# Row normalisation between two layers and the second layer's weight setup, put into one block with 64 chunks of four rows

## What was changed

The separate normalisation block of layer 0 is deleted, and its work is put into the setup block of layer 1. `gm` and `gs` are allocated outside both layers, and handed to both. The chunks are four rows instead of eight, 64 instead of 32, in straight code instead of a hardware loop, with four input buffers and three output buffers instead of two and two; these are views of the scan's tiles `hc` and `hst`, and the zeros for the border are a view of `yT`. On the sync queue the 22 loads of weights are issued first, then the two border rows, then the 64 loads of rows. VectorE first does what the setup needs ahead of the transposes, then normalises one chunk after each copy of a transposed tile (38 of them), and then the other 26 chunks. ScalarE issues the 64 stores after the exponential.

```diff
--- before.py
+++ after.py
@@ -42,8 +42,7 @@
         lw = sb("lw", [P, 1])
         lb = sb("lb", [P, 1])
         eps0 = sb("eps0", [P, 1])
-        gm = sb("gm", [P, 1])
-        gs = sb("gs", [P, 1])
+        gm, gs = T["gm"], T["gs"]
         held0 = sb("held0", [P, 1])
         held1 = sb("held1", [P, 10])
         mean_w = sb("mean_w", [P, P])
@@ -656,62 +655,6 @@
                     dve.wait_ge(s_f, 5)
 
 
-        with ExitStack() as c:
-            RN = 8
-            NC = N // RN
-            xa = c.enter_context(nc.sbuf_tensor("xa", [P, 2, RN, N], F32))
-            xb = c.enter_context(nc.sbuf_tensor("xb", [P, 2, RN, N + 2], F32))
-            z = c.enter_context(nc.sbuf_tensor("z", [P, N + 2], F32))
-            s_i = c.enter_context(nc.semaphore("s_iN"))
-            s_x = [c.enter_context(nc.semaphore(f"s_xN{h}")) for h in range(2)]
-            s_n = c.enter_context(nc.semaphore("s_nN"))
-            s_o = [c.enter_context(nc.semaphore(f"s_oN{h}")) for h in range(2)]
-            s_z = c.enter_context(nc.semaphore("s_zN"))
-
-            def chunks(eng, step):
-                step(0, 0)
-                step(1, 1)
-                with eng.Fori(1, NC // 2) as i:
-                    step(2 * i, 0)
-                    step(2 * i + 1, 1)
-
-            with nc.Block() as block:
-                @block.sync
-                def _(sp):
-                    sp.wait_ge(s_i, 1)
-                    for edge in (0, N + 1):
-                        sp.dma_start(T["xgp"][:, edge], z[:]).then_inc(s_z, 16)
-
-                    def step(k, h):
-                        wait(sp, s_n, k - 1)
-                        sp.dma_start(xa[:, h], T["x1T"][:, bass.ds(RN * k, RN), :]).then_inc(s_x[h], 16)
-                    chunks(sp, step)
-                    sp.wait_ge(s_z, 32)
-
-                @block.scalar
-                def _(act):
-                    def step(k, h):
-                        act.wait_ge(s_n, k + 1)
-                        act.dma_start(T["xgp"][:, bass.ds(RN * k + 1, RN), :], xb[:, h]).then_inc(s_o[h], 16)
-                    chunks(act, step)
-                    for h in range(2):
-                        act.wait_ge(s_o[h], 8 * NC)
-
-                @block.vector
-                def _(dve):
-                    nc.vector.memset(z[:], 0.0)
-                    nc.vector.memset(xb[:], 0.0).then_inc(s_i, 1)
-                    dve.wait_ge(s_i, 1)
-
-                    def step(k, h):
-                        dve.wait_ge(s_x[h], turns(k, h, 1))
-                        wait(dve, s_o[h], turns(k, h))
-                        nc.vector.tensor_scalar(xb[:, h, :, 1:N + 1], xa[:, h], gm[:], gs[:], ALU.subtract, ALU.mult).then_inc(s_n, 1)
-                    chunks(dve, step)
-
-
-
-
 def layer1(nc, T, H, W):
 
 
@@ -843,6 +786,19 @@
             s_tp = c2.enter_context(nc.semaphore("s_tp1"))
             s_cp = c2.enter_context(nc.semaphore("s_cp1"))
             s_a = c2.enter_context(nc.semaphore("s_a1"))
+
+
+            RN, NA, NO = 4, 4, 3
+            NC = H // RN
+            gm, gs = T["gm"], T["gs"]
+            xa = hc.rearrange("p a b -> p (a b)")[:, 0:NA * RN * W].rearrange("p (k r n) -> p k r n", k=NA, r=RN)
+            xb = hst.rearrange("p a b -> p (a b)")[:, 256:256 + NO * RN * (W + 2)].rearrange("p (k r n) -> p k r n", k=NO, r=RN)
+            z = yT.rearrange("p a b -> p (a b)")[:, 0:W + 2]
+            s_rows = [c2.enter_context(nc.semaphore(f"s_rows{h}")) for h in range(NA)]
+            s_put = [c2.enter_context(nc.semaphore(f"s_put{h}")) for h in range(NO)]
+            s_norm = c2.enter_context(nc.semaphore("s_norm"))
+            s_blank = c2.enter_context(nc.semaphore("s_blank"))
+            s_edge = c2.enter_context(nc.semaphore("s_edge"))
             with nc.Block() as block:
                 @block.sync
                 def _(sp):
@@ -869,12 +825,27 @@
                     for k in range(4):
                         for f in range(2):
                             sp.dma_start(dpw[:, k, f, 96:104], T["dt_projs_w"][k, f * P:(f + 1) * P, :]).then_inc(s_ld2, 16)
+                    sp.wait_ge(s_blank, 1)
+                    for edge in (0, H + 1):
+                        sp.dma_start(T["xgp"][:, edge], z).then_inc(s_edge, 16)
+                    for k in range(NC):
+                        wait(sp, s_norm, k - NA + 1)
+                        sp.dma_start(xa[:, k % NA], T["x1T"][:, RN * k:RN * k + RN, :]).then_inc(s_rows[k % NA], 16)
                     sp.wait_ge(s_ld, 16 * 14)
                     sp.wait_ge(s_ld2, 16 * 8)
+                    sp.wait_ge(s_edge, 32)
 
                 @block.vector
                 def _(dve):
+                    def norm(k):
+                        dve.wait_ge(s_rows[k % NA], 16 * (k // NA + 1))
+                        wait(dve, s_put[k % NO], 16 * (k // NO))
+                        if k == 0:
+                            dve.wait_ge(s_blank, 1)
+                        nc.vector.tensor_scalar(xb[:, k % NO, :, 1:W + 1], xa[:, k % NA], gm[:], gs[:], ALU.subtract, ALU.mult).then_inc(s_norm, 1)
                     nc.vector.memset(dpw, 0.0).then_inc(s_zero, 1)
+                    nc.vector.memset(z, 0.0)
+                    nc.vector.memset(xb, 0.0).then_inc(s_blank, 1)
                     nc.vector.memset(wx[:], 0.0).then_inc(s_v, 1)
                     nc.vector.memset(zeros[:], 0.0)
                     nc.vector.memset(xdbl[:], 0.0)
@@ -905,10 +876,12 @@
                     for n in range(18):
                         dve.wait_ge(s_tp, n + 1)
                         nc.vector.tensor_copy(wcf[:, n], misc[:, 0:P]).then_inc(s_cp, 1)
+                        norm(n)
                     n = 18
                     for f in range(2):
                         dve.wait_ge(s_tp, n + 1)
                         nc.vector.tensor_copy(wz[:, f], misc[:, 0:P]).then_inc(s_cp, 1)
+                        norm(n)
                         n += 1
                     for k in range(4):
                         for f in range(2):
@@ -917,21 +890,31 @@
                                 nc.vector.tensor_copy(wx[:, k, f, r:r + NST], misc[:, 8 + NST:8 + 2 * NST])
                             nc.vector.tensor_copy(wx[:, k, f, 16:32], misc[:, 8:8 + NST])
                             nc.vector.tensor_copy(wx[:, k, f, 96:104], misc[:, 0:8]).then_inc(s_cp, 1)
+                            norm(n)
                             n += 1
                     for k in range(4):
                         for f in range(2):
                             dve.wait_ge(s_tp, n + 1)
                             nc.vector.tensor_copy(wdt[:, k, f], misc[0:104, 0:P]).then_inc(s_cp, 1)
+                            norm(n)
                             n += 1
                     for f in range(2):
                         dve.wait_ge(s_tp, n + 1)
                         nc.vector.tensor_copy(wo[:, f], misc[:, 0:P]).then_inc(s_cp, 1)
+                        norm(n)
                         n += 1
+                    for k in range(n, NC):
+                        norm(k)
 
                 @block.scalar
                 def _(act):
                     act.wait_ge(s_ld, 16 * 14)
                     nc.scalar.activation(a4[:], a4[:], ACT.Exp).then_inc(s_a, 1)
+                    for k in range(NC):
+                        act.wait_ge(s_norm, k + 1)
+                        act.dma_start(T["xgp"][:, RN * k + 1:RN * k + 1 + RN, :], xb[:, k % NO]).then_inc(s_put[k % NO], 16)
+                    for h in range(NO):
+                        act.wait_ge(s_put[h], 16 * len(range(h, NC, NO)))
 
                 @block.tensor
                 def _(pe):
@@ -1755,8 +1738,10 @@
     first = {name[len("L0_conv_"):]: ap for name, ap in given.items() if name.startswith("L0_conv_")}
     second = {name[len("L1_conv_"):]: ap for name, ap in given.items() if name.startswith("L1_conv_")}
     consts = {name: given[name] for name in ("ident", "group", "pfwd", "pbwd", "selc")}
-    layer0(nc, {**first, **consts, "l0_ln_w": first["ln_w"], "l0_ln_b": first["ln_b"], "x": given["x"], "x1T": x1T, "xgp": xgp}, N)
-    layer1(nc, {**second, **consts, "x1T": x1T, "xgp": xgp, "out": out}, N, N)
+    with ExitStack() as ctx:
+        gm, gs = (ctx.enter_context(nc.sbuf_tensor(name, [P, 1], F32)) for name in ("gm", "gs"))
+        layer0(nc, {**first, **consts, "gm": gm, "gs": gs, "l0_ln_w": first["ln_w"], "l0_ln_b": first["ln_b"], "x": given["x"], "x1T": x1T, "xgp": xgp}, N)
+        layer1(nc, {**second, **consts, "gm": gm, "gs": gs, "x1T": x1T, "xgp": xgp, "out": out}, N, N)
 
 
 def kernel(**inputs):
```

## What the kernel has to compute

```python
def _gn(v, G=32, eps=1e-5):
    B_, H_, W_, C_ = v.shape
    g = v.reshape(B_, H_, W_, G, C_ // G)
    m = jnp.mean(g, axis=(1, 2, 4), keepdims=True)
    s = jnp.var(g, axis=(1, 2, 4), keepdims=True)
    return ((g - m) / jnp.sqrt(s + eps)).reshape(v.shape)

# layer 0: triangle attention with pair bias and a sigmoid gate
x = x + _L0_conv_ref(_gn(x), ...)
# layer 1: in_proj, 3x3 depthwise conv, SiLU, four-direction selective scan over
# 8x8 windows (16 states), layer norm, gate, out_proj
x = x + _L1_conv_ref(_gn(x), ...)
```

## Baseline

| | before |
|---|---|
| median of 3 runs | 27016.82 us (27005.35 to 27026.43) |
| profiled execution, its own time | 27017.94 us |
| profiled span | 27016.1 us |
| busy share of the span, VectorE / ScalarE / GpSimd / TensorE | 92% / 88% / 86% / 80% |
| chunks of rows, VectorE (line 709) | 32, 1346 ns each |
| bytes moved in all | 2865.47 MB, 106 GB/s over the span |

### Profiler output for the unedited kernel

The page is one execution under the profiler, slowest core; times in us unless marked ns, Lnnn a source line. Parts: engine busy times, 40 slices in busy tenths (PEclk is TensorE's granted clock), DMA queues, the critical chain, the costliest instruction groups (busy, mean ns, idle before and its releaser), DMA issues.

```text
span 27016.1 us, 494797 instructions
## 1 busy us (share of the span) xinstructions
PE 21747.3 (80%) x144686; PEld 16542.5 (61%) x144686; DVE 24925.4 (92%) x23231; ACT 23842.3 (88%) x49162; POOL 23352.2 (86%) x10372
## 2 busy tenths in 40 slices
PE   5997688888888888888888888888888888888887
PEld 1775466666666666666666666666666666666666
DVE  6776799999999999999999999999999999999999
ACT  5886789999998999989899998999999999999998
POOL 4000799999999999999999999999999999999999
PEclk8998899999999999999999999999999999999999
DMA  4113333333333333333333333333333333333333
GB/s 159 53 53 116 113 109 106 107 109 106 107 107 108 106 109 107 105 109 107 107 107 108 107 107 108 107 107 108 107 108 108 107 109 106 108 108 107 107 110 96
DMA packets 2188707, 2865.47 MB, mean 106 GB/s; under 512 B 695003, under 2 KB 964859, under 8 KB 2177787
## 3 DMA queue, kind: packets, MB, share of 16 engines
q1 hardware_dynamic: 2181978, 2803.33, 33.8%
q10 hardware_dynamic: 4608, 33.82, 0.3%
HBM read 2667.01 MB, written 169.74 MB: 105 GB/s over the span
## 4 chain that ended last, share of the span: by engine, by line
ACT 34%; PE 24%; issue 16%; DVE 11%; POOL 3%; ACTq 1%; DVEq 0%; POOLq 0%
DVE hst L1593 10%; ACT dAs L1460 9%; PE yps L1298 8%; ACT dbT L1482 8%; ACT dA L1460 6%; PE dbx L1283 5%; PE misc L1199 5%; PE misc L1218 2%; ACT vab L1415 2%; POOL hc L1670 1%; PE misc L1235 1%; DVE hc L1601 1%; ACT dbx L1460 1%; POOL dbu L1656 1%; PE cps L1260 1%
## 5 line engine op out<-in xcount | busy, mean ns | idle before, releaser
L1656 POOL TENSOR_TENSOR dbu<-dtu,bb 128x1024 f32<-128x1024 f32 x4096 | 9707.4, 2377 | 1030.0 <-DVE hst L1593 1019.6
L1593 DVE TENSOR_TENSOR_SCAN hst<-dA,dbu 128x1024 f32<-128x1024 f32 x4096 | 9338.3, 2280 | 539.0 <-ACT dA L1460 463.2
L1670 POOL TENSOR_TENSOR hc<-hst,cc 128x1024 f32<-128x1024 f32 x4096 | 9743.8, 2379 | 3.4 <-DVE hst L1593 3.4
L1298 PE MATMUL yps<-ident,hc 128*128 128x128 f32 x65536 | 8866.9, 281 | 329.9 <-POOL hc L1670 302.0
L1298 PEld LDWEIGHTS yps<-ident,hc 128*128 128x128 f32 x65536 | 7889.3, 146 | 1457.6 <-issue 868.9
L1593 DVE TENSOR_TENSOR_SCAN hst<-dAs,dbx 128x1024 f32<-128x1024 f32 x3584 | 8110.4, 2263 | 86.2 <-ACT dAs L1460 71.8
L1283 PE MATMUL dbx<-ident,dbT 128*128 128x128 f32 x28672 | 4077.1, 288 | 3114.0 <-DVE hst L1593 2605.3
L1482 ACT ACTIVATE dbT<-dtuT,bT 128x256 f32<-128x256 f32 x14336 | 6124.4, 495 | 18.2
L1283 PEld LDWEIGHTS dbx<-ident,dbT 128*128 128x128 f32 x28672 | 3326.6, 146 | 4449.5 <-DVE hst L1593 3191.0
L1460 ACT ACTIVATE dA<-dtv,aneg 128x508 f32<-128x508 f32 x8192 | 5289.4, 678 | 392.3 <-DVE hst L1593 387.1
L1460 ACT ACTIVATE dAs<-dtv,aneg 128x508 f32<-128x508 f32 x7168 | 4740.7, 710 | 308.0 <-DVE hst L1593 308.0
(11 more groups left out here) (188 smaller groups left out, 24975.3 us busy)
## 6 DMA issues: line engine op xcount, KB each, us to landing
bb<-l_bscr SPq DMA_DIRECT2D x1024, 1024.0 KB, 5.7
cc<-l_bscr SPq DMA_DIRECT2D x1024, 1024.0 KB, 5.5
bx<-l_bscr SPq DMA_DIRECT2D x1024, 256.0 KB, 6.1
xg<-xgp SPq DMA_DIRECT2D x512, 85.0 KB, 2.3
xgp<-xb ACTq DMA_DIRECT2D x32, 1032.0 KB, 9.7
xt<-in_x_dram SPq DMA_DIRECT2D x128, 256.0 KB, 2.8
l_xnT<-xo SPq DMA_DIRECT2D x128, 256.0 KB, 2.0
xn<-l_xnT SPq DMA_DIRECT2D x256, 128.0 KB, 2.2
```

Of the source, the lines that this page charges most:

```text
L1298: mm = pe.matmul(yps[:, p, f * P:(f + 1) * P], hc[:, u % HB, f * 512 + p * P:f * 512 + (p + 1) * P], ident[:], is_transpose=True, start=fi ...
L1593: nc.vector.tensor_tensor_scan(hst[:, v % 4, way], decays.rearrange("p f c -> p (f c)")[:, way], inputs.rearrange("p f c -> p (f c)")[:, way],
L1656: nc.gpsimd.tensor_tensor(to, dtu[:, step % 2], row.unsqueeze(1).to_broadcast([P, 2, 512]), ALU.mult).then_inc(s_inp, 1)
L1670: nc.gpsimd.tensor_tensor(hc[:, v % HB].rearrange("p (f c) -> p f c", f=2), hst[:, v % 4].rearrange("p (f c) -> p f c", f=2), row.unsqueez ...
```

## A guess before measuring

The prediction took the kernel, where the change acts, as bound first by transfers, then by a chain. Covering 51.7 us of setup less about 9 us given back gains some 42 us: 27017 - 42 = 26975 us, range 26955 to 27000.

## Timing with the edit

New time over old: 0.9963, so close to no change.

The changed kernel takes 26911.56 us (median of 7 runs, 26905.02 to 26934.9), the kernel before 27016.82 us (7 runs). The ratio is 0.9963, with a 95% interval of 0.9953 to 0.9972: about 105 us, or 0.37%, faster. That is beyond the range that was forecast.

The account below looks back on a forecast made before the run.

Parts of the forecast that it names:

- covering the setup block: Setup block after the row block: its 51.7 us go under the transfers, VectorE's added 18 us fitting its idle time.
- the row block's transfers were at their limit: Normalisation block: about 67 MB in and out, DMA engines busy 98% and 96% at 377 and 371 GB/s, bound by transfers.
- the main loop would take what it did before: Main loop of 24200 us: no change to it counted in the sum, only a risk of 0.4% slower.
- a later start and smaller chunks: Start of the merged block, and smaller chunks with TensorE idle longer before the main loop: gives back about 9 us.
- a lag of 9 to 10 us less 5.6: Merged block's start: first chunk normalised 9 to 10 us later, less 5.6 us of stream (four chunks, 2 MB) already in.
- 3 or 4 us more: Merged block and main loop's start: lost to smaller chunks and a TensorE idle longer when the main loop starts.
- 19 to 20 had been reckoned: Merged block: first chunk normalised about 19 to 20 us after its start, after weights, products and first transposed tile.
- deeper buffers as a possibility: Row transfers: deeper buffers might fill the DMA engines better, 5% on 180 us, 9 us more gain.
- its tiles move in memory, as a risk: Main loop: scan's tiles moved by two small tiles, 0.4% slower, ending about 27070 us; slower by over 0.2% had chance 0.05.

## Review

### Why the prediction missed the size, and what the gain is made of

The forecast was 26975 us, 42 us faster, all of it from covering the setup block with the transfers of the row block. The time fell by about 105 us. The direction was right, the size was 2.5 times too small, and two steps failed: that the row block's transfers were at their limit (12 to 20 us), and that the main loop would take what it did before (44 to 52 us). The largest part of the gain is thus not in the blocks that were changed but in where the code of the loop behind them now lies: with ScalarE's loop code alone moved to where the change puts it, the kernel before became 38 us faster.

**The covered setup was sized right.** The forecast was 51.7 us of setup removed, less about 9 us for a later start and smaller chunks. (Its own terms, a lag of 9 to 10 us less 5.6, and 3 or 4 us more, add up to 6 to 8 and not to 9; that changes the forecast by 1 to 3 us.) With the rows already in small chunks and deeper buffers, but in a block of their own, row block and setup took 222.7 us; merged they took 181.9. The cover is worth 41 us; the 11 us given back were not taken apart. The first chunk was normalised 20.6 us after the block's start, where 19 to 20 had been reckoned.

**The step that took the row block's transfers to be at their limit was wrong.** Their engines were 98% and 96% busy at 377 and 371 GB/s, and the forecast took 377 GB/s for what they could do, and left 9 us for deeper buffers as a possibility outside the sum. The limit was not there: with three buffers each way, in straight code and with unchanged chunks of eight rows, the same 67 MB went at 422 and 428 GB/s, and the block took 170.1 us instead of 190.2. With four and three buffers of four rows it was 413 and 416 GB/s and 170.7 us. So some 19 us against that trace, and 12 to 20 us against all six traces that have the old block (183 to 190 us), are the deeper queue with its straight code, of which the straight code is at most 5 us by an estimate from how soon transfers are issued (0.03 us after a chunk instead of 0.18, 32 chunks); the size of the pieces has no part in it. The busy share could not tell: it reads 0.98 at 377 GB/s and 1.01 at 422. What could have told is the same view in short slices, where the old block falls to between 218 and 350 GB/s every few slices. VectorE's waits could not: it waits for a store to leave its buffer nearly as long with three buffers (the second line) as with two (the first, kernel before).

```profile
DVE xb L709 <- DMA xgp<-xb: 122.1, 28, 6.5
...
DVE xb L697 <- DMA xgp<-xb: 104.5, 29, 4.3
```

The Trainium skill, "DMA: Bandwidth & Descriptors", section "Where 436 GB/s comes from", puts about 358 GB/s as the bound of transfers between HBM and SBUF, and 435 GB/s as that of the ports. By the first there would have been nothing to gain here. The traces do not agree with it: loads and stores together ran at 422 to 428 GB/s for 145 us, close under the second figure; the measurement decides.

**The step that left the main loop alone was wrong, and this is the largest single part, 44 to 52 us.** None of its instructions changed, and the only thing thought of was that its tiles move in memory, as a risk; moving them alone changed nothing (ratio 1.0003, 0.9993 to 1.0012). What had changed is where the loop's code lies in each engine's program. Of 127 passes of the main loop, 31 took about 190.7 us instead of 187.6 before, and 13 after. In a long pass that was looked at, TensorE stops 3.75 us at the head of the loop instead of 2.37, its granted clock then stays at the lower level (1.2 GHz) for about twice as long, and VectorE waits 3.4 us for a product instead of 1.2. The late end of the stop does not decide alone: in the kernel before it comes in 56 passes, and 25 of these are short.

The engine whose code matters most for the number of these passes is ScalarE. In the kernel before, 92 added waits (46 instructions) that move only ScalarE's loop code from instruction 738 to 784, where the change has it, gave 11 long passes and 38 us (ratio 0.9987, 0.9977 to 0.9996). In the changed kernel, moving it back to the same place within a group of 256 instructions gave 31 long passes, and left 57 us of the gain (ratio 0.9978, 0.9968 to 0.9988), about what the two blocks bring by themselves. This second side is weaker: it ran on another chip than the changed kernel, and its interval overlaps a little with that of the changed kernel (0.9953 to 0.9972). SyncE's code moved alone did nothing (1.0005). TensorE's and GpSimd's, which the change moves by two and three instructions, were not moved alone, but are not needed: the kernel before with ScalarE's code moved, and the changed kernel with VectorE's moved back, have the loops of ScalarE and VectorE at the same places within a group of 256 and those of the other three engines at different ones, and take 23865.1 and 23865.9 us from the first to the 128th pass. VectorE's code, which the change moved too, works the other way: its place costs 42 us in the kernel before (1.0016, 1.0006 to 1.0026) and perhaps 10 us in the changed one (26901.7 us with it moved back, against 26911.6, which is too close to be sure of). With the loop at instruction 1211 the instruction queue brings 11 packets in a pass, at 1101 and at 1357 it brings 6.

On that, the Trainium skill, "Runtime: NRT & Kernel Launch", section "Instruction fetch mechanics", says that an engine keeps two pages of 256 instructions (TensorE more), and that a taken branch to a page it does not hold stops it for a fetch. For these three places the number of packets agrees: by the count in the program VectorE's loop of 356 instructions lies in two such pages at 1101 and 1357, and in three at 1211, where about 5 more packets come in each pass. The waits agree as well, by this line of the kernel after, at the loop's head, 0.55 us in each of 121 passes (in the kernel before the same wait comes once, for 0.4 us):

```profile
DVE hst L1576 <- issue: 66.5, 121, 1.0
```

One kernel does not fit. With 32 chunks, three buffers each way and the blocks apart, VectorE's loop starts 127 instructions into a group and would end at 483, inside two pages; yet it has 11 packets in a pass, and the wait at the loop's head in about 100 passes (47.6 us in all). By that rule it would need over 29 instructions more than were counted, in its length or ahead of it, to reach a third page. Whether the count or the rule is off stays open.

**What stays open.** ScalarE's loop of 505 instructions lies in three such pages at every start that was tried, and the packets that are left when VectorE fetches nothing, 6 in a pass, keep their number; moving it changes only when they come (about 12, 60, 108 and 152 us of a pass, or 40, 88, 136 and 180). That this changes the number of long passes is measured by its result; the way from the one to the other was not found. The traces go a step further: between 6 us before a pass's first scan and 7 us after it, two packets of the other instruction queue, 8, come in 277 of the 288 long passes of all eleven traces, and in 489 of the 1109 others, so two packets go with a long pass and do not make one by themselves. The parts do not simply add either. VectorE's place cost 42 us in the kernel before; in the changed kernel, with ScalarE's loop moved back so that both lie at those same places, the 57 us left are what the two blocks give, and nothing remains for it. In the changed kernel as it is, it may cost 10 us. The kernel before with both engines' loops moved together was not run, so the 44 to 52 us are a remainder that the 38 us explain in the main, and not a sum of measured parts. And the chips differ: the kernel before took 27016 us on one and 26982 and 26987 on two others, the changed kernel itself was timed only in its own comparison. So the gain splits into 41 us from covering the setup, 12 to 20 us from the deeper queue, and 44 to 52 us, what is left of the 105, from the place of the loop's code; the last owes nothing to what the change does, only to where it puts what comes behind it.

### What to carry to other kernels

Before a block bound by transfers is taken to be at its limit, look at its rate in short slices: here a busy share of 98% went with dips in the rate, and a third buffer each way, in straight code, saved 12 to 20 us, up to 10% of the block, with the blocks left as they were. Setup work that needs little of the DMA engines can go under such a block; here it was worth its 52 us less 11 for the later start and what comes with it. And where a long hardware loop follows, a change ahead of it also moves the loop's code: compare the loop's time per pass in both traces before any of the difference is credited to the change, and test it by adding instructions without effect on one engine at a time, on the same chip, with several runs: one trace of the same program had 31 long passes and another 23.

### What the runs showed of the hardware that I had not expected

- A DMA busy share of 0.98 stood beside 377 GB/s, and 1.01 beside 422 to 428 GB/s, on the same transfers.
- Instructions without effect on the result, added ahead of a loop on one engine, changed a 27 ms kernel by 42 us up (VectorE) or 38 us down (ScalarE).
- In the kernel before passes came in two lengths, about 187.6 and 190.7 us, with few between. In 26 of the 31 long ones the granted clock stayed at 0.50 for 6.8 us near the pass's head instead of 3.4. All 31 had a stop of TensorE that ended late, but so had 25 short ones.
